# Masked cross attention by key: the mask added by an identity matmul on TensorE instead of by VectorE

## The chip, the cores and the metric

The kernel is written in Bass for one NeuronCore of a Trainium2 chip and runs as one launch on that core. The metric is the device time of the launch in microseconds (us), as the median of several runs. Engines are named TensorE (PE, with PEld for its weight loads), VectorE (DVE), ScalarE (ACT), GpSimd (POOL) and SyncE (SP).

## The reference, cut to what matters

A network of eight blocks runs over x, 16 batches of 256 tokens of width 256, each block with a layer norm ahead and a residual sum behind. The block that the change touches is the third cross attention, with a mask over 77 context tokens:

```python
def _L2_xattn_ref(q, k, v, W_q, W_k, W_v, W_o, mask):
    # 16 heads of 16; q: layernorm(x), k = v = ctx_1024 (16, 77, 256)
    ...
    scores = jnp.einsum('bhqd,bhkd->bhqk', Q, K) / jnp.sqrt(jnp.float32(DK))
    scores = jnp.where(mask, scores, jnp.float32(-1000000000.0))
    attn = jax.nn.softmax(scores, axis=-1)
    out = jnp.einsum('bhqk,bhkd->bhqd', attn, V)
    ...
    return out @ W_o
```

The mask has the shape 1 x 1 x 256 x 77 and is the same for every batch and head. All arithmetic is fp32.

## The kernel before

The program runs stage by stage; the stage in question is L2x. `cross` (L1088 and following) builds two streams with `tiled_stream` (L733), each with its own four PSUM banks A, Bb, C, Db (banks 0 to 3 and 4 to 7). Stream x handles the batches 2i + x, so eight rounds i do the 16 batches. The same function without a mask, and with biases on queries, keys, values and output, makes the cross attention of the last stage (L3x), later in the same program: where a line has two forms, L2x takes the `masked` one and L3x the other.

A batch goes through two generators. `..._scores`: the query matmuls (L865), the scores with tokens on the partitions in two token blocks (`by_token_pe`, L812), from which VectorE takes each token's maximum for each head (`maxima_dve`; for L2x it first adds the mask with L1035 and then reduces with L1042), and a transposition of the negated maxima (L880, copied by ScalarE in L948). `..._values`: the scores once more with the 77 keys on the partitions (`by_key_pe`), once for each half c of the heads; there each of the four banks holds two heads by 256 tokens. The product of keys and queries (L823, contraction over 32 rows, four row tiles side by side, one to a bank) is followed by a product that adds the negated maxima (L826, same shape). In L2x VectorE then adds the mask (`fillT`, 77 x 256, zero or minus 2 to the 100th) while it moves each bank to SBUF (L1061, four to a half), and one ScalarE activation does the exponential of the whole half in place (L957). In L3x ScalarE reads each bank itself (L961, four to a half). `mix_pe` multiplies by the values and by ones (L842, L847), VectorE takes the reciprocal of the sums (L1069) and multiplies (L1072), and TensorE does the output projection (L901). Before it stand the values of the next batch (L794), behind it the transpositions of its normed tokens (L803).

The order on each engine is fixed by the program: `both` lets stream 1 (leading) and stream 0 (following) take turns, one `yield` at a time, and stream 1 is half a round ahead. One round of TensorE is, in this order: half c0 by key of stream 1, queries of stream 0; half c1 of stream 1, token block 0 of stream 0; mix of stream 1, token block 1 of stream 0; keys, values, output of stream 1, maxima of stream 0; and the same eight turns with the streams exchanged. Every engine works through its queue in order and waits on semaphores: `free` waits until a bank's previous content is taken, `ready` until it is written, `taken` until its present content has been read.

The names that the change touches: `by_key_pe` (L817), `mix_pe` (L831), `act_values` (L951), `dve_values` (L1052), the semaphore link E (`El`, L756) between the exponential and the mix, `ident` (an identity matrix in SBUF) and `fillT`, which the stage makes once at its start (L1143, L1154).

Of the kernel before, what the change touches and what calls it, by code (L numbers as in the profile page):

```python
# [6 lines left out]
ALU = mybir.AluOpType  # L7
ACT = mybir.ActivationFunctionType
AXIS_X = mybir.AxisListType.X

P = 128
# [3 lines left out]
TOK = 256  # L15
NT = TOK // P
S2 = 77
H = 16
HD = D // H
# [112 lines left out]
def program(nc, a, out, nb, stages, ctx):  # L132
# [17 lines left out]
    psum = ctx.enter_context(nc.psum_tensor("psum", [P, 8, 512], F32))  # L150
# [35 lines left out]
    ident = const("ident")  # L186

    def bank(b, n=512, parts=P):
        return psum[0:parts, b, 0:n]
# [32 lines left out]
    def link(name):  # L222
        if name not in links:
            links[name] = Link(sem, name)
        return links[name]
# [88 lines left out]
    for s in stages:  # L314
        for n, after in LOADED_FOR[s].items():
            k = len([x for x in stages if after and STAGES.index(x) <= STAGES.index(after)])
# [416 lines left out]
    def tiled_stream(s, x, area, steps, n, X_of, context_of, done, masks=None):  # L733
# [4 lines left out]
        biased, masked = s != "L2x", s == "L2x"  # L738
        wt = W[s]
        fill, fillT = masks or (None, None)  # L740
        f = front[x]
        c0 = 4 * x
# [9 lines left out]
        plan_uses(s, n, {c0: "T Q S0 S1 P0 P1 O", c0 + 1: "V S0 S1 P0 P1 D", c0 + 2: "S0 S1 N P0 P1 Y",  # L752
                         c0 + 3: "c K S0 S1 P0 P1"},
                  **{f"context{x}": "c", f"Kd{x}": "K", f"mixed{x}": "r0 r1 r2", f"summed{x}": "r0 r1 r2",
                     **({f"E{x}": "c0 c1", f"shown{x}": "j0 j1"} if masked else {})})
        El, Kdl, context_l, mixed, summed, shown = (link(f"{k}{x}") for k in ("E", "Kd", "context", "mixed", "summed", "shown"))  # L756

        def free(eng, b, i, use):
            eng.wait_ge(b.free, b.n(s, i, use))
# [1 line left out]
        def ready(eng, b, i, use):  # L761
            eng.wait_ge(b.ready, b.n(s, i, use) + 1)

        def taken(eng, b, i, use):
            eng.wait_ge(b.free, b.n(s, i, use) + 1)
# [51 lines left out]
        def by_key_pe(pe, i, c):  # L817
            for r in range(4):
                free(pe, banks[r], i, f"P{c}")
            for e in range(2):  # L820
                for r in range(4):
                    g = slice(32 * r, 32 * r + 32)
                    pe.matmul(psum[0:S2, c0 + r, e * TOK:(e + 1) * TOK], Kd[g, c, e, :], QT[g, c, :], start=True, stop=False)  # L823
                for r in range(4):
                    g = slice(32 * r, 32 * r + 32)
                    ins = pe.matmul(psum[0:S2, c0 + r, e * TOK:(e + 1) * TOK], select[g, 2 * c + e, :], nmT[g, :],  # L826
                                    start=False, stop=True)
                    if e:
                        ins.then_inc(banks[r].ready, 1)

        def mix_pe(pe, i):  # L831
            free(pe, A, i, "O")
            free(pe, Bb, i, "D")
            for c in range(KD):
                if masked:
                    pe.wait_ge(El.ready, El.n(s, i, f"c{c}") + 1)
                else:
                    for r in range(2, 4):
                        taken(pe, banks[r], i, f"P{c}")
                for e in range(2):  # L840
                    for r in range(4):
                        ins = pe.matmul(psum[32 * r:32 * r + 32, c0, c * TOK:(c + 1) * TOK], V[:, 8 * c + 2 * r + e, :],  # L842
                                        PT[:, c, r, e, :], start=e == 0, stop=e == 1)
                        if c and e:
                            ins.then_inc(A.ready if r == 3 else mixed.ready, 1)
                    for r in range(4):
                        ins = pe.matmul(psum[32 * r:32 * r + 32, c0 + 1, c * TOK:(c + 1) * TOK], halves_of_ones[0:S2, e, :],  # L847
                                        PT[:, c, r, e, :], start=e == 0, stop=e == 1)
                        if c and e:
                            ins.then_inc(Bb.ready if r == 3 else summed.ready, 1)  # L850
# [99 lines left out]

        def act_values(act, i, more):  # L951
            for c in range(KD):
                if masked:
                    for r in range(4):
                        taken(act, banks[r], i, f"P{c}")
                    p = PT[:, c].rearrange("p r e t -> p (r e t)")
                    act.activation(p, p, ACT.Exp, scale=HD ** -0.5).then_inc(El.ready, 1)  # L957
                else:
                    for r in range(4):
                        ready(act, banks[r], i, f"P{c}")  # L960
                        act.activation(PT[:, c, r].rearrange("p e t -> p (e t)"), bank(c0 + r, parts=S2), ACT.Exp,  # L961
                                       scale=HD ** -0.5).then_inc(banks[r].free, 1)
                yield
            if more:
                context_act(act, i + 1)
            yield
            if more:
                keys_act(act, i + 1)
                hT_act(act, i + 1)
            yield  # L970
# [82 lines left out]
        def dve_values(dve, i, more):  # L1053
            step = steps[0]
            if more:
                f.ln_stats(dve, s, i + 1, step, X_of(i + 1))
            for c in range(KD):
                if masked:
                    for r in range(4):
                        ready(dve, banks[r], i, f"P{c}")  # L1060
                        dve.tensor_tensor(PT[:, c, r], bank(c0 + r, parts=S2).rearrange("p (e t) -> p e t", e=2),  # L1061
                                          fillT.unsqueeze(1).broadcast_to([S2, 2, TOK]), ALU.add).then_inc(banks[r].free, 1)
                if c and more:
                    apply_dve(dve, i + 1, False)
                yield
            dve.wait_ge(summed.ready, summed.n(s, i, "r2") + 1)
            dve.wait_ge(mixed.ready, mixed.n(s, i, "r2") + 1)
            ready(dve, Bb, i, "D")
            dve.reciprocal(rden.rearrange("p a b -> p (a b)"), bank(c0 + 1)).then_inc(Bb.free, 1)  # L1069
            ready(dve, A, i, "O")  # L1070
            taken(dve, Bb, i, "D")
            dve.tensor_tensor(OT.rearrange("p a b -> p (a b)"), bank(c0), rden.rearrange("p a b -> p (a b)"),  # L1072
                              ALU.mult).then_inc(A.free, 1)
            yield
            if more:
                values_dve(dve, i + 1)
            ready(dve, C, i, "Y")
            xt = X_of(i).rearrange("p t d -> p (t d)")
            dve.tensor_tensor(xt, bank(c0 + 2), xt, ALU.add).then_inc(C.free, 1)
            taken(dve, C, i, "Y")  # L1080
            if biased:
                dve.tensor_tensor(X_of(i), X_of(i), row(s + "_bo").unsqueeze(1).broadcast_to([P, NT, D]),
                                  ALU.add).then_inc(done, 1)
            else:
                dve.memset(pad[:, x:x + 1], 0.0).then_inc(done, 1)
            yield
# [2091 lines left out]
```

## Time and profile before

| what | us |
|---|---|
| median of 3 runs | 5727.61 (5725.47 to 5730.0) |
| the profiled execution's own time | 5729.7 |
| its span in the trace | 5727.9 |
| the masked stage L2x, from about 3838 to 4246 | 408 |
| TensorE busy in that stage | 314.83 |
| VectorE busy in that stage | 285.88 |
| ScalarE busy in that stage | 105.63 |

### The profile page before, as it was taken

The page shows a single profiled execution, that of the slowest core. Times are in us where ns is not written, and L with a number is a line of the kernel's source. Part 1 is how long each engine was busy: PE and PEld are TensorE (multiplying, and loading weights), DVE is VectorE, ACT ScalarE, POOL GpSimd, SP SyncE. Part 2 cuts the span into 40 slices and gives each one's busy share as a digit, 9 for nine tenths or more (in the row PEclk, how much of TensorE's full clock was granted, in tenths as well). Part 3 has the DMA queues.
Part 4 walks back from the last instruction along what each step waited for, and adds up shares of the span by engine and source line. Part 5 has one row for each costly group of instructions (what it writes and reads, how often), then busy time and mean ns, then how long its engine had stood idle before and what let it go on. Part 6 is the DMA issues. An engine that isn't in the chain of part 4 may idle for free.

```text
span 5727.9 us, 70981 instructions
## 1 busy us (share of the span) xinstructions
PE 4573.3 (80%) x24260; PEld 3396.0 (59%) x24260; DVE 2555.1 (45%) x6046; ACT 1993.6 (35%) x4023; POOL 964.8 (17%) x822
## 2 busy tenths in 40 slices
PE   5878787878677888888888888878767778769997
PEld 4656565656555656666666666655545555567665
DVE  3565656565633443443344344337752235442113
ACT  2444444444433343343343433422222223212221
POOL 1121212121201212211121221110000000031004
PEclk7888888888877988889898888988878889869999
DMA  2000000000020000000000000010000010211113
GB/s 94 1 1 1 1 1 1 1 1 1 0 72 2 1 1 1 1 1 1 1 1 1 1 1 1 1 54 4 3 0 0 0 48 3 68 67 49 47 46 104
DMA packets 73839, 97.58 MB, mean 17 GB/s; under 512 B 8044, under 2 KB 62336, under 8 KB 73472
## 3 DMA queue, kind: packets, MB, share of 16 engines
q1 hardware_dynamic: 63648, 74.08, 3.9%
q0 software_dynamic: 6144, 16.79, 0.9%
q10 hardware_dynamic: 3808, 3.67, 0.2%
q8 instruction: 133, 2.18, 0.2%
q14 instruction: 106, 0.87, 0.1%
HBM read 63.31 MB, written 31.20 MB: 16 GB/s over the span
## 4 chain that ended last, share of the span: by engine, by line
issue 51%; PE 27%; POOL 10%; DVE 9%; ACT 3%; DMA 0%; DVEq 0%; POOLq 0%; SPq 0%; ACTq 0%; another core or an unknown queue 0%
PE psum L1880 4%; POOL arena L2410 4%; POOL arena L2825 3%; PE psum L2728 2%; PE psum L1895 2%; DVE arena L1069 2%; PE psum L1852 1%; PE psum L901 1%; PE psum L2739 1%; PE psum L842 1%; PE psum L847 1%; POOL arena L2021 1%; PE psum L823 1%; DVE arena L1061 1%; POOL arena L613 1%
## 5 line engine op out<-in xcount | busy, mean ns | idle before, releaser
L2616 PE MATMUL psum<-arena,hT 128*128 128x512 f32 x768 | 375.5, 642 | 63.3 <-ACT hT L2751 63.3
L2728 PE MATMUL psum<-arena 128*128 128x256 f32 (+1 forms) x1536 | 402.0, 420 | 29.9 <-ACT arena L2795 29.9
L370 POOL TENSOR_TENSOR rstd<-variance,minus_half 128x2 f32<-128x2 f32 x128 | 91.0, 711 | 1691.1 <-DVE variance L356 1691.1
L2728 PEld LDWEIGHTS psum<-arena 128*128 128x128 f32 (+1 forms) x1536 | 299.9, 201 | 125.7 <-issue 60.4
L472 PE MATMUL psum<-consts,arena 128*77 128x128 f32 x512 | 107.7, 379 | 267.8 <-ACT arena L593 195.9
L2410 POOL TENSOR_TENSOR arena<-arena 128x1024 f32<-128x1024 f32 x128 | 245.2, 1935 | 404.6 <-ACT arena L2346 329.7
L2819 POOL TENSOR_TENSOR small<-small,minus_half 128x16 f32<-128x16 f32 x64 | 209.5, 3274 | 608.6 <-DVE small L2857 608.6
L2773 ACT ACTIVATE arena<-arena,small 128x256 f32<-128x256 f32 (+1 forms) x512 | 225.2, 442 | 235.8 <-DVE small L2895 235.8
L2616 PEld LDWEIGHTS psum<-arena,hT 128*128 128x128 f32 x768 | 155.1, 210 | 242.2 <-issue 237.4
L1880 PE MATMUL psum<-arena 128*128 x568 | 266.9, 592 | 0.0
L472 PEld LDWEIGHTS psum<-consts,arena 128*77 128x77 f32 x512 | 86.6, 211 | 283.8 <-ACT arena L593 205.7
L2257 PE MATMUL psum<-hT,arena 128*128 128x256 f32 x1024 | 242.8, 392 | 0.9 <-DVE arena L2427 0.9
L2903 DVE TENSOR_TENSOR arena<-psum,small 128x512 f32<-128x512 f32 x64 | 44.3, 692 | 407.8 <-PE psum L2672 236.4
L2938 DVE SCALAR_TENSOR_TENSOR arena<-psum,cols,arena 128x256 f32<-128x256 f32 x192 | 88.7, 480 | 305.6 <-ACT arena L2804 160.6
L2257 PEld LDWEIGHTS psum<-hT,arena 128*128 128x128 f32 x1024 | 202.0, 200 | 30.4 <-DVE arena L2427 1.3
L2469 DVE SCALAR_TENSOR_TENSOR arena<-arena,small 128x1024 f32<-128x1024 f32 x96 | 194.3, 2024 | 3.4
L2739 PE MATMUL psum<-arena 128*128 128x256 f32 (+1 forms) x768 | 190.7, 393 | 0.7 <-DVE arena L2938 0.7
L2460 DVE SCALAR_TENSOR_TENSOR arena<-arena,small 128x1024 f32<-128x1024 f32 x128 | 180.7, 1411 | 20.1 <-ACT arena L2356 20.1
L2825 POOL TENSOR_TENSOR arena<-arena 128x256 f32<-128x256 f32 x256 | 189.1, 768 | 0.0
L2627 PE MATMUL psum<-consts,arena 128*128 128x128 f32 x512 | 86.0, 322 | 119.7 <-DVE arena L2870 119.7
L2168 DVE TENSOR_TENSOR arena<-psum,arena 128x512 f32<-128x512 f32 x71 | 49.1, 692 | 263.7 <-PE psum L1880 263.7
L2277 PE MATMUL psum<-arena,hT 128*128 128x512 f32 x256 | 154.7, 762 | 14.8 <-DVE arena L2427 14.8
(337 smaller groups left out, 10083.9 us busy)
## 6 DMA issues: line engine op xcount, KB each, us to landing
arena<-L_sorted SPq DMA_DIRECT2D x71, 128.0 KB, 2.1
L_sorted_out<-arena SPq DMA_DIRECT2D x71, 128.0 KB, 1.7
L_sorted<-arena SPq DMA_DIRECT2D x17, 512.0 KB, 6.5
arena<-in_ctx SPq DMA_DIRECT2D x64, 77.0 KB
arena<-in_L3f_g SPq DMA_DIRECT2D x9, 512.0 KB, 7.0
arena<-in_L3f_u SPq DMA_DIRECT2D x9, 512.0 KB, 7.8
arena<-in_L3f_d SPq DMA_DIRECT2D x9, 512.0 KB, 8.7
out<-X SPq DMA_DIRECT2D x16, 256.0 KB, 2.6
```

The costliest lines, as they stand in the source:

```text
L472: ins = pe.transpose(psum[0:S2, c0 + g % 2, q * P:(q + 1) * P], Pj[j][:, g * GRP + q, :], ident)
L1880: ins = pe.matmul(bank(b), slotsT[t % 2][:, k, :], arena[:, bass.ds(at + (q * KD + k) * FF3, FF3)], start=k == 0, stop=k == KD - 1)
L2257: ins = pe.matmul(psum[:, b, q * TOK:(q + 1) * TOK], wt[n][:, k, m * P:(m + 1) * P], hT[:, k, :], start=k == 0, stop=k == KD - 1)
L2410: pool.tensor_tensor(S[hh], x, y, ALU.add).then_inc(S_l.ready, 1)
L2460: dve.scalar_tensor_tensor(E[hh % 2], S[hh].rearrange("p a b -> p (a b)"), thr[:, j, hh:hh + 1], E[hh % 2], ALU.is_ge, ALU.mult).then_inc( ...
L2469: dve.scalar_tensor_tensor(G[j], E[hh % 2], rz[:, j, hh:hh + 1], G[j], ALU.mult, ALU.add, accum_out=left[:, j, 0:1] if last else None).the ...
L2616: ins = pe.matmul(bank(c0 + c), hT[:, k, j * P:(j + 1) * P], wt["wqkv"][:, k, c * INNER:(c + 1) * INNER], start=k == 0, stop=k == KD - 1)
L2728: ins = pe.matmul(psum[0:M, c0 + c, 0:TOK], wt["w1"][:, k, at + m * P:at + m * P + M], hsT[:, k, :], start=k == 0, stop=k == KD - 1)
L2739: ins = pe.matmul(psum[:, c0, j * D:(j + 1) * D], hid[0:M, m, j * P:(j + 1) * P], wt["w2"][0:M, m, :], start=m == 0, stop=m == NHC - 1)
L2773: ins = act.activation(Pj[j][:, hh, :], Pj[j][:, hh, :], ACT.Exp, scale=QK_SCALE, bias=nmax[:, j, hh:hh + 1], accum_out=den[:, j, hh:hh + 1])
L2819: pool.tensor_tensor(rn[:, j, :], ssq[:, j, :], minus_half[:, 0:2 * WH], ALU.pow).then_inc(rn_l.ready, 1)
L2825: ins = pool.tensor_tensor(other[j][:, c, :, a_], qk[j][:, c, :, b_], sin["ab".index(l)][n][:, j, a_].unsqueeze(1).broadcast_to([P, WH, HA ...
```

## The change

In the masked stage `by_key_pe` issues four more matmuls ahead of each group of four: the mask `fillT` (77 rows, 256 tokens) times a 77 x 77 identity, one product to each bank, as the first of three that accumulate there. VectorE's four additions to a half (L1061) are gone. ScalarE no longer does one exponential of 77 x 2048 in place but, as in L3x, four of 77 x 512 from the banks, and each frees its bank. `mix_pe` waits on the banks instead of the link E, which is no longer used.

```diff
@@ by_key_pe
             for e in range(2):
+                if masked:
+                    for r in range(4):
+                        pe.matmul(psum[0:S2, c0 + r, e * TOK:(e + 1) * TOK], ident[0:S2, 0:S2], fillT, start=True, stop=False)
                 for r in range(4):
                     g = slice(32 * r, 32 * r + 32)
-                    pe.matmul(psum[0:S2, c0 + r, e * TOK:(e + 1) * TOK], Kd[g, c, e, :], QT[g, c, :], start=True, stop=False)
+                    pe.matmul(psum[0:S2, c0 + r, e * TOK:(e + 1) * TOK], Kd[g, c, e, :], QT[g, c, :], start=not masked, stop=False)
@@ mix_pe
-                if masked:
-                    pe.wait_ge(El.ready, El.n(s, i, f"c{c}") + 1)
-                else:
-                    for r in range(2, 4):
-                        taken(pe, banks[r], i, f"P{c}")
+                for r in range(2, 4):
+                    taken(pe, banks[r], i, f"P{c}")
@@ act_values
-                if masked:
-                    for r in range(4):
-                        taken(act, banks[r], i, f"P{c}")
-                    p = PT[:, c].rearrange("p r e t -> p (r e t)")
-                    act.activation(p, p, ACT.Exp, scale=HD ** -0.5).then_inc(El.ready, 1)
-                else:
-                    for r in range(4):
-                        ready(act, banks[r], i, f"P{c}")
-                        act.activation(PT[:, c, r].rearrange("p e t -> p (e t)"), bank(c0 + r, parts=S2), ACT.Exp,
-                                       scale=HD ** -0.5).then_inc(banks[r].free, 1)
+                for r in range(4):
+                    ready(act, banks[r], i, f"P{c}")
+                    act.activation(PT[:, c, r].rearrange("p e t -> p (e t)"), bank(c0 + r, parts=S2), ACT.Exp,
+                                   scale=HD ** -0.5).then_inc(banks[r].free, 1)
@@ dve_values
-                if masked:
-                    for r in range(4):
-                        ready(dve, banks[r], i, f"P{c}")
-                        dve.tensor_tensor(PT[:, c, r], bank(c0 + r, parts=S2).rearrange("p (e t) -> p e t", e=2),
-                                          fillT.unsqueeze(1).broadcast_to([S2, 2, TOK]), ALU.add).then_inc(banks[r].free, 1)
```

TensorE in the loop of L2x, from stream 1's queries (L865) over half c0 by key of stream 0 to stream 1's first token block (L812). Before:

```order
L865 MATMUL psum<-hT,arena 128x256 x4
L765 REGISTER_ALU
L823 MATMUL psum<-arena 77x256 x4
L826 MATMUL psum<-arena,consts 77x256 x4
L823 MATMUL psum<-arena 77x256 x4
L826 MATMUL psum<-arena,consts 77x256 x4
L869 REGISTER_ALU
L759 REGISTER_ALU x4
L812 MATMUL psum<-arena 128x154 x8
```

With the change, where L823 is the mask's product, and L826 and L829 are the two old ones:

```order
L865 MATMUL psum<-hT,arena 128x256 x4
L765 REGISTER_ALU
L823 MATMUL psum<-small,consts 77x256 x4
L826 MATMUL psum<-arena 77x256 x4
L829 MATMUL psum<-arena,consts 77x256 x4
L823 MATMUL psum<-small,consts 77x256 x4
L826 MATMUL psum<-arena 77x256 x4
L829 MATMUL psum<-arena,consts 77x256 x4
L869 REGISTER_ALU
L759 REGISTER_ALU x4
L812 MATMUL psum<-arena 128x154 x8
```

Nothing else moved: eight full products stand in each half by key, four ahead of each packed group, with the same neighbours.

ScalarE in the same loop, half c0 of stream 1 (banks 4 to 7) and the copies of stream 0's queries (L942), with what each row waits for. Before:

```order
L765 REGISTER_ALU [waits bank5_free]
L765 REGISTER_ALU [waits bank6_free]
L957 ACT_TABLE_LOAD
L957 ACTIVATE arena<-arena 77x2048 [waits bank7_free]
L762 REGISTER_ALU
L942 ACTIVATE arena<-psum 128x256 [waits bank0_ready]
```

With the change:

```order
L955 ACT_TABLE_LOAD
L955 ACTIVATE arena<-psum 77x512 [waits bank4_ready]
L762 ISA
L955 ACTIVATE arena<-psum 77x512 [waits bank5_ready]
L762 REGISTER_ALU
L955 ACTIVATE arena<-psum 77x512 [waits bank6_ready]
L762 REGISTER_ALU
L955 ACTIVATE arena<-psum 77x512 [waits bank7_ready]
L762 REGISTER_ALU
L942 ACTIVATE arena<-psum 128x256 [waits bank0_ready]
```

The exponentials now wait for TensorE (ready) instead of for VectorE (free), and the load of the exponential's table stands ahead of every wait on banks, where before it stood behind the waits on banks 4 to 6.

## Rows read from the trace of the kernel before

**Rows 1.** Sums by stretch: stretch, length; busy by engine (records), granted clock, DMA.

```profile
3838.00:4246.00 408.00, 314.83 (x3136) 207.89 (x3136) 285.88 (x478) 105.63 (x151) 22.45 (x32) 0.81 0.05 15
4092.50:4140.15 47.65, 37.27 (x394) 24.62 (x393) 35.73 (x61) 13.40 (x19) 2.79 (x4) 0.86 0.01 3
4713.00:4751.00 38.00, 30.97 (x395) 21.91 (x394) 21.66 (x40) 14.47 (x31) 2.79 (x4) 1.00 0.01 4
4872.40:4913.30 40.90, 33.87 (x395) 23.82 (x393) 21.60 (x40) 14.46 (x31) 2.79 (x4) 0.92 0.01 4
```

**Rows 2.** VectorE's timeline, L2x: stream 0's reciprocals that open and close five rounds.

```profile
3950.54 3.36 DVE L1069 RECIPROCAL arena<-psum 128x512 f32<-128x512 f32 x1 [2.23 <-PE psum L847]
...
4187.87 3.36 DVE L1069 RECIPROCAL arena<-psum 128x512 f32<-128x512 f32 x1 [2.23 <-PE psum L847]
```

**Rows 3.** Groups by line, 3830 to 4260 us: busy, mean ns; idle before, releasers.

```profile
L1061 DVE TENSOR_TENSOR arena<-psum,small 77x512 f32<-77x512 f32 x128 | 79.3, 679 | 41.8 <-PE psum L826 40.9
L957 ACT ACTIVATE arena<-arena 77x2048 f32<-77x2048 f32 x32 | 61.2, 1912 | 78.4 <-DVE arena L1061 78.4
...
L1042 DVE TENSOR_REDUCE arena<-arena 128x16 f32<-128x1232 f32 x32 | 46.0, 1436 | 4.3 <-DVE arena L1035 0.2
```

**Rows 4.** Timeline, one L2x round: start, duration; idle before and who ended it.

```profile
4101.16 0.67 PE L823 MATMUL psum<-arena 32*77 32x256 f32 x8
...
4103.06 1.99 PE L865 MATMUL psum<-hT,arena 128*128 128x256 f32 x8
...
4105.43 1.28 ACT L957 ACT_TABLE_LOAD   x1 [3.56 <-DVE arena L1061]
...
4120.69 0.60 PE L803 MATMUL psum<-consts,h 128*128 128x128 f32 x4
...
4122.17 1.89 PE L865 MATMUL psum<-hT,arena 128*128 128x256 f32 x8
...
4123.99 0.67 PE L823 MATMUL psum<-arena 32*77 32x256 f32 x8
...
4125.98 2.48 DVE L1061 TENSOR_TENSOR arena<-psum,small 77x512 f32<-77x512 f32 x4 [1.61 <-PE psum L826]
...
4128.49 1.91 ACT L957 ACTIVATE arena<-arena 77x2048 f32<-77x2048 f32 x1 [3.73 <-DVE arena L1061]
...
4128.51 0.67 PE L823 MATMUL psum<-arena 32*77 32x256 f32 x8 [2.03 <-DVE arena L1061]
```

**Rows 5.** Sums by stretch, columns as in Rows 1, where the clock falls in that round.

```profile
4128.50:4134.30 5.80, 3.59 (x68) 2.58 (x72) 5.54 (x10) 2.00 (x2) 0.00 (x0) 1.00 0.00 0
4134.30:4140.15 5.85, 5.54 (x51) 2.25 (x44) 3.49 (x8) 1.81 (x1) 0.00 (x0) 0.50 0.00 0
4140.15:4147.50 7.35, 6.42 (x21) 4.80 (x20) 4.47 (x3) 1.04 (x4) 0.70 (x1) 0.50 0.07 21
```

**Rows 6.** Timeline of one round of the unmasked twin L3x, all engines.

```profile
4713.03 3.36 DVE L1069 RECIPROCAL arena<-psum 128x512 f32<-128x512 f32 x1 [2.82 <-PE psum L847]
...
4719.62 0.67 PE L823 MATMUL psum<-arena 32*77 32x256 f32 x8
...
4720.34 1.28 ACT L961 ACT_TABLE_LOAD   x1
...
4721.64 2.04 ACT L961 ACTIVATE arena<-psum 77x512 f32<-77x512 f32 x4
...
4723.73 0.67 PE L823 MATMUL psum<-arena 32*77 32x256 f32 x8 [0.22 <-ACT arena L961]
...
4725.71 2.04 ACT L961 ACTIVATE arena<-psum 77x512 f32<-77x512 f32 x4 [1.31 <-PE psum L826]
...
4726.84 0.64 PE L842 MATMUL psum<-arena 77*32 77x256 f32 x8 [0.62 <-ACT arena L961]
...
4730.69 3.36 DVE L1069 RECIPROCAL arena<-psum 128x512 f32<-128x512 f32 x1 [2.82 <-PE psum L847]
...
4751.01 3.36 DVE L1069 RECIPROCAL arena<-psum 128x512 f32<-128x512 f32 x1 [2.82 <-PE psum L847]
```

More of the change, by code:

```diff
@@ L754, in tiled_stream @@
                   **{f"context{x}": "c", f"Kd{x}": "K", f"mixed{x}": "r0 r1 r2", f"summed{x}": "r0 r1 r2",
-                     **({f"E{x}": "c0 c1", f"shown{x}": "j0 j1"} if masked else {})})
-        El, Kdl, context_l, mixed, summed, shown = (link(f"{k}{x}") for k in ("E", "Kd", "context", "mixed", "summed", "shown"))
+                     **({f"shown{x}": "j0 j1"} if masked else {})})
+        Kdl, context_l, mixed, summed, shown = (link(f"{k}{x}") for k in ("Kd", "context", "mixed", "summed", "shown"))
         def free(eng, b, i, use):
```

## The prediction, on record before the result was known

> **What bounds the kernel now.** I read the sums by stretch first, to see how much of the time the touched stage holds: L2x is 408 of 5727.9 us, with TensorE busy 77% and VectorE 70% [rows 1]. Neither is full, so the question is which wait ends last. Eight rounds do the stage; stream 0's reciprocals open and close a round, and five of them take 4187.87 - 3950.54 = 237.33 us, 47.47 us a round [rows 2]. The timeline of a round then shows a chain that hops from engine to engine [rows 4]: a half by key starts on TensorE at 4123.99, VectorE's four mask additions start at 4125.98 (1.99 later) and take 2.48, and only then may TensorE start the next half, at 4128.51, because the additions are what frees the banks; TensorE had stood idle 2.03 us for them. ScalarE's exponential starts at 4128.49, also behind them. So the additions lie on the path, and taking them away is worth something. What takes their place lies on the path too.
>
> The program holds a second look at the same work: L3x runs the same function with the same tiles, without the mask, with ScalarE reading the banks. Its round goes from reciprocal to reciprocal in 4751.01 - 4713.03 = 37.98 us [rows 6] at full clock, and 40.90 us in a later one at a mean granted clock of 0.92 [rows 1]. The changed L2x is this twin plus the mask's products. The whole forecast is built on that.
>
> **What the change removes.** 128 additions of 679 ns, four to a half, four halves to a round, so 4 x 2.48 = 9.92 us of VectorE a round [rows 3, 4]; with them the single exponential of 1.91 us behind them [rows 3], replaced by four that take 2.04 us together and start when TensorE is done [rows 6]. From the start of one half to the start of the next on the same stream is 4.52 us now (4123.99 to 4128.51) [rows 4] and 4.11 in the twin (4719.62 to 4723.73) [rows 6]: the freeing of the banks gets only 0.41 us faster. The larger gain is behind the last half: in the twin the mix may start 1.13 us after the first exponential does (4725.71 to 4726.84), and no longer waits for additions and then an exponential. The load of the exponential's table, 1.28 us, which now starts when ScalarE is already late for it (4105.43, behind a wait for the additions) [rows 4], stands ahead of the waits as in the twin (4720.34, while TensorE still works on the half) [rows 6]; with a longer half on TensorE it is covered entirely, so I cost it at nothing. VectorE's other waits: the additions were queued between the maxima and the layer norm, and nothing there gets later. In L2x the maxima take one reduction of 1.44 us more than in the twin [rows 3]. They start once stream 0's token block is done, just behind stream 1's second half by key, and the reciprocal follows that half by 4730.69 - 4725.71 = 4.98 us at least, of which the twin's own maxima fill a part; the extra 1.44 us are hidden by the rest. With that cover gone they would cost at most 1.44 us twice a round.
>
> The removed part as a whole: 47.47 - 37.98 = 9.49 us a round at full clock. Part of this is the clock itself. In the L2x round TensorE waits for VectorE, the granted clock falls to 0.50 at about 4134.3 after a stretch in which TensorE was busy 3.59 of 5.80 us, and stays there over mix, values and output [rows 5].
>
> **What it adds.** Four matmuls ahead of each group, two groups to a half: 8 a half, 32 a round, 256 in all. The mask has 77 rows and the identity 77 columns, so they fit no 32-row tile and can't run side by side as the old products do. The nearest row is the query block, four fp32 matmuls of 128x256 in eight records: it starts at 4122.17 and the packed products behind it at 4123.99, 1.82 us for four full matmuls and the passage to packed ones [rows 4]; the 77 rows instead of 128 make no difference that a row suggests, the 256 tokens that stream through are the same. The upper bound is the 1.99 us that such a block spans to its modelled end [rows 4]. So a half gets 2 x 1.82 = 3.64 to 2 x 1.99 = 3.98 us. The passage from packed to full products is seen once: the half by key of 32 records starts at 4101.16 and the full ones behind it at 4103.06 [rows 4], 1.90 us, which leaves little for the passage. I take 3.70. For the range below, overlap between full and packed products could save 0.2 us a half.
>
> The rule of the Trainium skill that speaks against this edit is in "TensorEngine Tiling (Array Packing)", Key Properties: changing the tiling mode drains TensorE. The rows just read agree in kind, and put the drain at a tenth or two of a microsecond; each half gets up to four such changes, and by a drain of 0.2 us each the sum would rise by no more than 0.8 x 4 x 8 = 26 us.
>
> Do the 3.70 us lie on the path? TensorE's idle times in the twin come behind each half (waits for the exponentials at 4723.73 and 4726.84 [rows 6]); they start when the half's last product is done, so a longer half shifts them and doesn't fill them. The exponential, the freeing of the banks, the next half, the mix, the reciprocal: all follow in series. Nothing that waited for VectorE in the twin is hidden behind the mask's products either. All four halves of a round count: 4 x 3.70 = 14.80 us.
>
> **The sum.** A round at full clock becomes 37.98 + 14.80 = 52.78 us, against 47.47: 5.31 more, 8 x 5.31 = 42.5 us for the stage. If the clock falls as it does in the twin's later rounds, 40.90 - 37.98 = 2.92 us a round come on top, 65.9 us in all. TensorE is busier than in the twin ((30.97 + 14.80) / 52.78 = 87% against 81%), but its idle spots around the reciprocals are the same as there. I take half of the loss: 37.98 + 14.80 + 1.46 = 54.24 us a round, 6.77 more, 8 x 6.77 = 54.2 us. The first and the last round, where one stream's neighbours are missing, I count as the others. No other stage changes: the weights of later stages wait for other stages' ends, and no DMA is moved. The profiled execution took 5729.7 us with 1.8 outside its span; it becomes 5729.7 + 54.2 = 5783.9, and as it lies 2.1 above the median of the runs shown, the forecast is 5782 us, 0.9% slower.
>
> **Rivals.**
> (a) The busier TensorE holds the full clock. Then the time is 5727.6 + 42.5 = 5770. For it: the twin's round at 1.00 [rows 1]. Against: the same twin's later rounds at 0.92 [rows 1], with the same waits. By the Trainium skill's "TensorE: Matmul & The Clock Gate", Loop structure matters more than you think, matmuls issued back to back keep the clock up, which favours this rival; the twin's later rounds don't bear it out in full.
> (b) The clock falls in every round, 65.9 us, 5794; and where it also lies over four of the mask's matmuls, at half speed, another 1.85 us a round, 15 us, 5808. Against: in L2x the falls came after waits that the change removes [rows 5].
> (c) Faster: the product with the identity goes through TensorE in one pass, as the transpositions do, which use the same identity and leave one record to a block instead of two: four of 128 tokens are x4 at 4120.69 [rows 4]. Then a half gets 8 matmuls in half the time, 1.85 us, a round is 37.98 + 7.40 = 45.38 us, and the time is 5727.6 - 8 x 2.09 = 5711. The point from which it decides is (47.47 - 37.98) / 4 = 2.37 us a half. Against: it is issued as an ordinary matmul, and only transpositions show one record.
> (d) No change, 5728: a half gets 2.37 us by chance, for instance because 77 rows and columns stream faster than the 128x128 row. Nothing shows that.
>
> **How the numbers follow.** Forecast, 5765 to 5790 around 5782: 0.55. Rival (a), 5762 to 5775: 0.20. Rival (b), 5790 to 5808: 0.17. Rival (c): 0.05, (d): 0.03. The range leaves (c) and (d) out. Its low end is (a) with 0.2 us less a half, 5770 - 0.2 x 4 x 8 = 5764, and 2 us for the first and last round; its high end is (b) with most of the half-speed mask products. A measurement of this kernel can tell about 0.2%, 11.5 us, from no change: faster 0.05, same 0.03, slower 0.92.
>
> **What would show it.** In the changed trace: rounds of about 53 to 56 us between stream 0's reciprocals; 3.6 to 4.0 us more from a half's first matmul to its first exponential (1.99 now); L823 records x512 at about the full block's pace, two to a product; the table load ahead of its wait; VectorE's busy time down by 79 us and its waits for L847 longer; a granted clock in the stage above 0.81. The prediction is wrong in its size if a mask product leaves one record or runs beside others, and in its sign only if a half grows by less than 2.37 us.

## The result, and the profile after

| | before | after |
|---|---|---|
| median, us | 5728.36 (5725.47 to 5730.0, 4 runs) | 5832.2 (5824.19 to 5833.46, 4 runs) |
| the profiled execution's own time | 5729.7 | 5831.5 |
| its span | 5727.9 | 5829.6 |
| L2x, from the copy of the mask (L1154) to the next stage's first maximum | 410.6 | 510.7 |
| mean of the seven rounds between stream 0's reciprocals | 48.2 | 60.2 |

The ratio is 1.0179, with a 95% interval of 1.0161 to 1.0197: 1.8% slower, nearly twice what was forecast, and above the range. L2x grew by 100.1 of the span's 101.7 us. What lies ahead of it is 0.9 us shorter and what lies behind it 2.6 us longer, so the difference is in L2x. From here on "the stage" is the length of the table's fourth row; the sums by stretch go from 3838 to about its end.

The page of the changed kernel, first lines:

```profile
span 5829.6 us, 71878 instructions
...
PE 4703.7 (81%) x24772; PEld 3474.4 (60%) x24772; DVE 2478.0 (43%) x5918; ACT 1997.3 (34%) x4119; POOL 965.6 (17%) x822
```

Groups by line of the changed kernel, 3830 to 4360 us: busy and mean ns, then idle before and the releasers.

```profile
L823 PE MATMUL psum<-small,consts 77*77 77x256 f32 x512 | 138.4, 418 | 16.3 <-ACT arena L955 14.7 <-ACT arena L948 1.5
...
L955 ACT ACTIVATE arena<-psum 77x512 f32<-77x512 f32 x128 | 65.4, 590 | 190.6 <-PE psum L829 190.6
```

L1061 of [rows 3] is gone, and the exponentials (L955, four where L957 was one) wait for TensorE instead of VectorE, 190.6 us in all where L957 had waited 78.4. VectorE is busy 2478.0 us, 77 less than before (2555.1), and the mask's products are there in the number foreseen: 256 products, x512 records, two to a product. Nothing is wrong with the count of the work. The sums by stretch say where the time is; columns as in [rows 1], first the stage, then a short round and a long one of stream 0:

```profile
3838.00:4345.00 507.00, 438.36 (x3648) 280.76 (x3648) 209.61 (x347) 109.26 (x247) 21.91 (x32) 0.85 0.04 11
4035.89:4092.68 56.79, 49.71 (x459) 32.65 (x457) 26.43 (x45) 13.77 (x31) 2.79 (x4) 0.94 0.01 3
4153.55:4217.15 63.60, 57.00 (x457) 35.91 (x456) 26.43 (x45) 13.76 (x31) 2.79 (x4) 0.82 0.01 2
```

TensorE is busy 86% of the stage, against 77% in [rows 1], and the clock's mean rose from 0.81 to 0.85. Yet two rounds with the same instructions differ by 6.8 us, the longer one at the lower clock. The seven rounds take 63.7, 57.4, 56.8, 60.9, 63.6, 56.0 and 63.0 us: the shortest is 56.0, and the forecast had 54.24. A fall of the clock lengthens every record under it, so part of the higher busy share is the clock's and not the products'.

The timeline of the changed kernel holds the same half by key at both clock levels. First at full clock, start, duration, idle before and its releaser:

```profile
4100.66 1.89 PE L823 MATMUL psum<-small,consts 77*77 77x256 f32 x8
...
4101.47 1.28 ACT L955 ACT_TABLE_LOAD   x1
4102.48 0.67 PE L826 MATMUL psum<-arena 32*77 32x256 f32 x8
...
4103.51 1.95 PE L823 MATMUL psum<-small,consts 77*77 77x256 f32 x8
4105.39 0.67 PE L826 MATMUL psum<-arena 32*77 32x256 f32 x8
...
4106.51 2.04 ACT L955 ACTIVATE arena<-psum 77x512 f32<-77x512 f32 x4 [3.76 <-PE psum L829]
...
4199.41 1.95 PE L823 MATMUL psum<-small,consts 77*77 77x256 f32 x8 [1.59 <-ACT arena L955]
...
4203.06 3.70 PE L823 MATMUL psum<-small,consts 77*77 77x256 f32 x8
...
4208.70 2.04 ACT L955 ACTIVATE arena<-psum 77x512 f32<-77x512 f32 x4 [9.35 <-PE psum L829]
...
4209.88 1.08 PE L842 MATMUL psum<-arena 77*32 77x256 f32 x8 [0.17 <-issue]
...
4217.15 3.36 DVE L1058 RECIPROCAL arena<-psum 128x512 f32<-128x512 f32 x1 [4.22 <-PE psum L847]
...
4222.35 3.41 PE L901 MATMUL psum<-arena 128*128 128x256 f32 x8
...
4226.03 1.89 PE L823 MATMUL psum<-small,consts 77*77 77x256 f32 x8
```

From a half's first matmul to its first exponential it is 5.85 us at full clock (4100.66 to 4106.51), where [rows 4] has 1.99: 3.86 us more. The table load at 4101.47 waits for nothing, as foreseen. In a later round TensorE first waits 1.59 us for ScalarE's exponentials of the half before, and about 2 us into the half that follows, behind its first four mask products, the clock falls: the next eight records of L823 take 3.70 us in place of 1.89, the half 9.29 us (4199.41 to 4208.70), and the mix, from 4209.88 to the reciprocal at 4217.15, 7.27. Sums of those stretches in the changed kernel:

```profile
4193.00:4199.40 6.40, 4.82 (x58) 2.88 (x56) 1.56 (x4) 2.04 (x4) 0.00 (x0) 1.00 0.00 0
4199.40:4208.47 9.07, 9.06 (x49) 4.96 (x53) 2.24 (x4) 0.00 (x0) 0.00 (x0) 0.62 0.00 0
4208.47:4217.15 8.68, 8.51 (x86) 4.52 (x79) 3.07 (x6) 2.04 (x4) 0.00 (x0) 0.50 0.00 0
4217.15:4226.00 8.85, 8.05 (x28) 6.11 (x27) 4.58 (x4) 1.04 (x4) 0.70 (x1) 0.53 0.07 18
```

After an idle time of 1.59 us TensorE works without a pause, 9.06 of 9.07 and 8.51 of 8.68 us, and the clock falls to 0.50 and stays there until the output's full matmuls (L901). Each wait is short; what follows it runs at half speed for some 24 us.

By the Trainium skill's "TensorE: Matmul & The Clock Gate", Loop structure matters more than you think, matmuls kept back to back stay at the full clock. These rows differ: behind the one wait of 1.59 us TensorE had no idle spot worth naming for 17.75 us, and the clock was 0.62 and 0.50. Here the measurement decides.

### The profile page after: what moved, and what is told of

Same layout as the page of the kernel before. It is cut to its first block, busy times and chain, and to the rows that moved or that the text cites. A ratio compares the mean times of both kernels' runs of the same rounds, so it can differ in the third digit from the quotient of the medians.

```text
span 5829.6 us, 71878 instructions
## 1 busy us (share of the span) xinstructions
PE 4703.7 (81%) x24772; PEld 3474.4 (60%) x24772; DVE 2478.0 (43%) x5918; ACT 1997.3 (34%) x4119; POOL 965.6 (17%) x822
## 4 chain that ended last, share of the span: by engine, by line
issue 49%; PE 30%; POOL 10%; DVE 7%; ACT 3%; DMA 0%; POOLq 0%; SPq 0%; ACTq 0%; DVEq 0%; another core or an unknown queue 0%
PE psum L1869 4%; POOL arena L2399 4%; POOL arena L2814 3%; PE psum L2717 2%; PE psum L823 2%; PE psum L1884 2%; DVE arena L1058 2%; PE psum L901 1%; PE psum L826 1%; PE psum L1841 1%; PE psum L2728 1%; PE psum L842 1%; ACT arena L955 1%; PE psum L847 1%; POOL arena L2010 1%
## 5 line engine op out<-in xcount | busy, mean ns | idle before, releaser
L955 ACT ACTIVATE arena<-psum 77x512 f32<-77x512 f32 x256 | 130.7, 590 | 233.6 <-PE psum L829 233.5
```

## The experiments

The two theories: **work**, the products cost more than 3.70 us a half, and **clock**, they cost about that and the rest is TensorE at 1.2 GHz. The rivals to the second within it are what holds the clock down: the waits, or the products themselves with their 77 of 128 rows. The recorded expectations use letters: theory A says that the missed time comes with the products, at half speed where the clock is low; rival B says that it lies in the removal; theory C says that TensorE's short waits bring the clock down.

**E1, the additions gone and nothing in their place.**

```diff
-                if masked:
-                    for r in range(4):
-                        pe.matmul(psum[0:S2, c0 + r, e * TOK:(e + 1) * TOK], ident[0:S2, 0:S2], fillT, start=True, stop=False)
```

> The changed kernel with the eight mask products of each half by key left out and nothing in their place, so the output lacks the mask in the second set of scores. It prices the removal alone: VectorE's additions gone, ScalarE reading the banks. Theory A (removal gains what the twin stage promised; the 50 us that were missed come from the products, half speed and all): rounds of 38 to 41 us, 5665 to 5690 us in all. Rival B (the stage without its additions is slower than its unmasked twin, and the missed time is in the removal): rounds of 44 us or more, 5705 us or more.

Measured: 5664.63 us against 5732.24, ratio 0.9887 (0.9871 to 0.9904). The stage is 340.7 us, 69.9 less than before, and its seven rounds take 37.6 to 41.1 us, theory A's 38 to 41 and not rival B's 44 or more. The kernel leaves the mask out of the second set of scores.

**E2, the mask's products added and the additions kept** (in the kernel before).

```diff
+                if masked:
+                    for r in range(4):
+                        pe.matmul(psum[0:S2, c0 + r, e * TOK:(e + 1) * TOK], ident[0:S2, 0:S2], fillT, start=True, stop=False)
```

> The kernel before with the mask products of the change put in and VectorE's additions kept: the mask counts twice, which leaves the result as it is. It prices the addition alone. By full-clock block lengths alone (3.9 us a half, as between the first matmul and the first exponential in the changed trace) it would be 5728 + 8 x 15.6 = 5853 us. Theory A says more than that, since TensorE at half clock takes twice as long for them: 5870 to 5910. Rival B (products cost their full-clock length and no more) says 5845 to 5860.

Measured: 5886.55 us, ratio 1.0272 (1.0255 to 1.0289); stage 562.0. So the products cost 151.4 us on the kernel before and 170.0 on E1 (340.7 to 510.7), where the forecast's 4 x 3.70 x 8 = 118.4 would do at full clock. The removal is worth 51.3 us beside the products (562.0 to 510.7) and 69.9 without them. This is in theory A's 5870 to 5910; products at their full-clock length alone would have given 5845 to 5860. The removal by itself went much as foreseen (8 x 9.49 = 75.9), though beside the products it brings less; the added part is what was too small.

**E3, products for one of the two groups of a half.**

```diff
-                if masked:
+                if masked and not e:
```

> The changed kernel with the mask products only for the first token-group e = 0 of each half (four in place of eight), so half of the output lacks the mask by key. If the price is linear in the number of products, it lies midway between e1 and the changed kernel, near 5755. Theory A, with a clock that falls more when the products are there, allows a bend: under 5740 if few products still let the clock come back, over 5770 if the fall is caused by any of them.

Measured: 5736.35 us, ratio 1.0012 (1.0003 to 1.0022); stage 415.0. The middle between E1 and the change would be 5748 (the recorded 5755 is off). Half of the output lacks the mask by key. The first half of the products costs 74.3 us of stage, the second 95.7. The sums by stretch, E1 and E3:

```profile
3838.00:4174.00 336.00, 262.94 (x3136) 189.23 (x3136) 208.12 (x343) 109.54 (x247) 21.59 (x31) 0.94 0.05 16
```

```profile
3838.00:4250.00 412.00, 338.88 (x3392) 234.12 (x3392) 210.33 (x348) 109.21 (x247) 22.44 (x32) 0.91 0.04 13
```

The clock falls with every product added, 0.94, 0.91, 0.85, though each makes TensorE busier (78, 82 and 86%). By the means, 2 x (1 - 0.94) x 336 = 40 us of E1's stage stand at half clock, 2 x (1 - 0.91) x 412 = 74 of E3's and 2 x (1 - 0.85) x 507 = 152 of the change's. That is the first sign against the forecast's step.

**E5, the same product over all 128 rows**, the mask's lower 51 rows zero.

```diff
-                        pe.matmul(psum[0:S2, c0 + r, e * TOK:(e + 1) * TOK], ident[0:S2, 0:S2], fillT, start=True, stop=False)
+                        pe.matmul(psum[0:S2, c0 + r, e * TOK:(e + 1) * TOK], ident[:, 0:S2], fillT, start=True, stop=False)
```

> The changed kernel with the mask's product over 128 rows in place of 77 (the rows beyond 77 are zeros times the rest of the identity). The same stream of 256 tokens and the same result. If rows don't count for the length, a block of four stays at 1.82 to 1.92 us at full clock. If the clock falls because the products use too little of the array, the rounds get shorter than the changed kernel's 60.2 us, towards 54, and the time towards 5785. If only waits make it fall, it stays at 5832.

Measured: 5800.7 us against 5730.62, ratio 1.0123 (1.0106 to 1.014); stage 478.5. The instructions are as many and as long, and the stage is 32 us shorter. Group and sum of E5:

```profile
L823 PE MATMUL psum<-small,consts 128*77 128x256 f32 x512 | 128.1, 395 | 16.4 <-ACT arena L955 14.9 <-ACT arena L948 1.5
```

```profile
3838.00:4314.00 476.00, 401.49 (x3648) 265.63 (x3648) 210.78 (x352) 109.12 (x247) 22.44 (x32) 0.92 0.04 12
```

The idle time ahead of L823 is the same as in the changed kernel (16.4 us); only the clock differs, 0.92 against 0.85, and with it the mean record, 395 against 418 ns. Multiplying 51 more rows by zero makes the kernel faster. So the number of rows that a product uses bears on the clock, and "work" can't explain the difference. It isn't all of it: the rounds are 56.2 us on average, between the 54 of the one expectation and the 60.2 of the other.

**E6, TensorE's waits filled.** Three full matmuls whose result nobody reads (a later product overwrites it) stand in each of the two waits: stream 0's for the exponentials between its halves, and both streams' for the reciprocal ahead of the values. **E9** has only the second, **E10** only the first.

```diff
+        def keep_busy(pe, n, out):
+            for _ in range(n):
+                pe.matmul(out, wt["wq"][:, 0, 0:P], wt["wk"][:, 0, :], start=True, stop=True)
@@ by_key_pe
+            if masked and c and x == 0:
+                free(pe, A, i, f"P{c}")
+                keep_busy(pe, 3, bank(c0, 256))
@@ ahead of values_pe
+                if masked:
+                    free(pe, C, i, "Y")
+                    keep_busy(pe, 3, bank(c0 + 2, 256))
```

> The changed kernel with TensorE kept at work in two of its waits: three full 128x128 by 256 matmuls (1.3 us at full clock) ahead of the next batch's values, while VectorE takes the reciprocal, and three in stream 0's wait for its exponentials before the second half by key; they write banks that nothing reads before they are overwritten. Theory C (TensorE's short waits make the granted clock fall, and the half-clock stretches cost the missed 6 us a round): the clock in the stage rises from 0.85 to over 0.95 and the rounds fall from 60.2 to 54 or 55 us, 5780 to 5795 us in all, although work was added. Rival (the waits are not what lowers the clock, or the half-clock stretches lie in waits anyway): 5832 us or more.

> The changed kernel with only the first of e6's two additions: three full matmuls ahead of the next batch's values, in the wait for VectorE's reciprocal. Theory C without a favourite among the waits: part of e6's 50 us comes back, 5795 to 5815 us. If the half-clock stretches are all set off by the wait for the exponentials, it stays near 5832; if all by the wait for the reciprocal, it reaches 5782.

> The changed kernel with only the second of e6's additions: three full matmuls in stream 0's wait for its exponentials ahead of the second half by key. The counterpart of e9: 5795 to 5815 us if both waits set off their own stretch; e9 and e10 together may get back more than e6 if either alone were enough.

The kernel before took 5730.62 us beside E6 and 5731.67 beside E9 and E10.

| | median, us | ratio (95%) | stage, us | mean round, us |
|---|---|---|---|---|
| change | 5832.2 | 1.0179 (1.0161 to 1.0197) | 510.7 | 60.2 |
| E9, the reciprocal's wait | 5822.21 | 1.0154 (1.0139 to 1.017) | 503.1 | 58.8 |
| E10, the exponentials' wait | 5798.43 | 1.0113 (1.0097 to 1.0128) | 477.5 | 55.6 |
| E6, both | 5782.35 | 1.009 (1.0073 to 1.0107) | 463.5 | 53.6 |

Sums of E6, one round between stream 0's reciprocals and the stage:

```profile
4050.00:4103.60 53.60, 50.47 (x476) 33.79 (x474) 26.34 (x45) 13.88 (x31) 2.80 (x5) 1.00 0.01 3
3838.00:4298.00 460.00, 416.40 (x3780) 277.57 (x3780) 209.43 (x348) 109.65 (x247) 22.45 (x32) 0.95 0.04 13
```

Its timeline, stream 0's filled wait and the half behind it, to the round's end and the next:

```profile
4062.93 1.56 PE L819 MATMUL psum<-arena 128*128 128x256 f32 x6
4064.39 1.95 PE L830 MATMUL psum<-small,consts 77*77 77x256 f32 x8
...
4070.30 2.04 ACT L965 ACTIVATE arena<-psum 77x512 f32<-77x512 f32 x4 [5.97 <-PE psum L836]
...
4075.35 3.36 DVE L1068 RECIPROCAL arena<-psum 128x512 f32<-128x512 f32 x1 [1.33 <-PE psum L854]
...
4128.95 3.36 DVE L1068 RECIPROCAL arena<-psum 128x512 f32<-128x512 f32 x1 [1.33 <-PE psum L854]
```

More work, and 50 us less. All seven rounds take 53.6 us, a whole round stands at 1.00, and the stretch behind the wait that took 9.29 us in the changed kernel takes 5.91 (4064.39 to 4070.30), the mix behind it 3.87 (4071.48, its first product, to 4075.35) instead of 7.27. The clock theory is shown by this: the fillers can do nothing but occupy TensorE, and they give back 510.7 - 463.5 = 47.2 us. The two waits don't simply add: 7.6 and 33.2 us alone, 47.2 together. E9 missed its 5795 to 5815, E10 lies in it.

Where the clock still falls tells the two waits apart. Sums of a round of E9, up to stream 0's second half by key, then the half with the start of its mix, and the rest; then of E10, from a reciprocal of stream 1 to the values, over values and output, and the rest up to the next one:

```profile
3977.92:4020.50 42.58, 38.69 (x339) 26.03 (x337) 20.99 (x36) 11.83 (x27) 2.79 (x4) 1.00 0.01 4
4020.55:4031.50 10.95, 10.78 (x66) 5.95 (x67) 2.38 (x5) 1.18 (x3) 0.00 (x0) 0.57 0.00 0
4031.50:4035.76 4.26, 4.26 (x68) 2.47 (x68) 2.91 (x5) 0.86 (x2) 0.00 (x0) 0.91 0.00 0
```

```profile
4000.55:4004.00 3.45, 1.92 (x27) 1.59 (x25) 3.35 (x1) 0.66 (x3) 0.70 (x1) 1.00 0.00 0
4004.00:4008.00 4.00, 4.00 (x11) 3.07 (x12) 3.73 (x7) 0.00 (x0) 0.00 (x0) 0.57 0.00 0
4008.00:4030.34 22.34, 21.07 (x218) 13.98 (x217) 9.15 (x20) 5.62 (x12) 0.70 (x1) 1.00 0.00 0
4030.34:4055.70 25.36, 22.54 (x214) 14.40 (x211) 10.20 (x18) 7.49 (x16) 1.40 (x2) 1.00 0.02 6
```

In this round of E9 the low clock begins behind the unfilled wait for the exponentials alone, in this one of E10 behind the unfilled wait for the reciprocal alone, and the other falls of both between 3960 and 4210 begin at the same places. One thing stays open: the fillers are full 128x128 products, and E5 shows that rows count. No run put fillers of 77 rows into the waits, or full ones where TensorE is busy anyway, so whether the clock is held by the filled time or by the fillers' rows isn't told apart.

**E7, one 512-column product to a bank** in place of two of 256, four a half and fewer passages between packed and full products.

```diff
+            if masked:
+                for r in range(4):
+                    pe.matmul(bank(c0 + r, parts=S2), ident[0:S2, 0:S2], fillT.unsqueeze(1).broadcast_to([S2, 2, TOK]), start=True, stop=False)
             for e in range(2):
-                if masked:
-                    for r in range(4):
-                        pe.matmul(psum[0:S2, c0 + r, e * TOK:(e + 1) * TOK], ident[0:S2, 0:S2], fillT, start=True, stop=False)
```

> The changed kernel with four mask products of 512 columns (both token groups of a bank at once) in place of eight of 256: the same columns in half the instructions, and one stretch of full products in a half in place of two. If a passage between full and packed products costs 0.1 to 0.2 us, a half gets 0.2 to 0.4 us shorter, 6 to 13 us in all: 5819 to 5826 us. If it costs nothing, 5832.

Measured: 5798.95 us, ratio 1.0122 (1.0105 to 1.0139); stage 482.4, clock 0.90. A half of E7 at full clock:

```profile
4113.84 3.60 PE L822 MATMUL psum<-small,consts 77*77 77x512 f32 x8
...
4119.35 2.05 ACT L955 ACTIVATE arena<-psum 77x512 f32<-77x512 f32 x4 [4.65 <-PE psum L829]
```

5.51 us instead of 5.85, for two passages and four products fewer: at most 0.17 us a passage, and 0.34 x 32 = 11 us for the stage, which is what was expected. Of the 28.3 us that the stage lost, the other 17 weren't expected, and go with the clock (0.85 to 0.90). The passages that the forecast took from [rows 4] were priced about right.

**E4, mask and identity in bf16**, so that a product leaves one record.

```diff
-                        pe.matmul(psum[0:S2, c0 + r, e * TOK:(e + 1) * TOK], ident[0:S2, 0:S2], fillT, start=True, stop=False)
+                        pe.matmul(psum[0:S2, c0 + r, e * TOK:(e + 1) * TOK], ident16[0:S2, 0:S2], fill16, start=True, stop=False)
```

> The changed kernel with the mask and the identity held as bf16, in which zero, one and minus 2 to the 100th are exact; the products still accumulate in fp32 PSUM. If a bf16 product leaves one record of half an fp32 record's length, a half grows by about 0.9 us plus two passages between full and packed products (0.1 to 0.3 us) instead of 3.9. Theory A: rounds of 42 to 45 us, 5685 to 5715 us, faster than both kernels. If the price of the products is in the passages between packed and full products and not in their length, it stays above 5760.

Measured: 5741.64 us, ratio 1.0017 (1.0007 to 1.0026); stage 411.8. Its timeline, a half at full clock, and its sum of one round:

```profile
4094.01 0.60 PE L824 MATMUL psum<-small 77*77 77x256 bf16 x4
...
4097.26 2.04 ACT L956 ACTIVATE arena<-psum 77x512 f32<-77x512 f32 x4 [1.15 <-PE psum L830]
```

```profile
4059.83:4107.61 47.78, 40.70 (x426) 27.86 (x424) 26.43 (x44) 13.76 (x31) 2.79 (x4) 0.89 0.01 3
```

A half is 3.25 us (4094.01 to 4097.26), 1.26 more than before, well under the break-even of 2.37. By that a round is 37.98 + 4 x 1.26 = 43.0 us and the kernel faster, as was expected (5685 to 5715); but five of the seven rounds are 47.8, the one shown at a clock of 0.89. Even the cheap product loses its gain to the clock. **E8** is E4 with E6's fillers:

> The bf16 mask products of e4 together with the added matmuls of e6. At full clock a half is 1.23 us longer than the unmasked twin's, so a round is 37.98 + 4.9 = 42.9 us; e4 took 47.8. Theory C: the added matmuls bring it to 43 to 44.5 us a round, 5690 to 5705 us in all, faster than the kernel before. Rival: 5735 to 5745 us, as e4.

Measured: 5701.47 us, ratio 0.9946 (0.993 to 0.9963); stage 380.3, six rounds of 43.1 us. The 43.0 of the sum comes out once the clock holds.

**E11, the fillers in the kernel before.** The question was whether the clock cost the kernel before as much as the change.

> The kernel before with e6's added matmuls at the same two places (in stream 0's wait for VectorE's additions, and ahead of the values). Its rounds of 47.5 us have 14 us at half clock, over mix, values and output, which I put at 3.9 us a round. Theory C: 5697 to 5715 us, faster than before, and then the change's own price at a steady clock is e6 minus this run, 10 us a round less whatever clock loss is left. If VectorE alone sets the rounds of before, the added matmuls bring nothing: 5728 us or more.

Measured: 5729.24 us, ratio 0.9995 (0.9986 to 1.0004); stage 410.9. Sum of its stage, the wait ahead of its mix, and stream 0's second fillers (L819) with the values behind them:

```profile
3838.00:4246.00 408.00, 333.48 (x3268) 226.19 (x3268) 285.72 (x480) 105.74 (x151) 22.44 (x32) 0.85 0.04 15
```

```profile
4134.67 0.64 PE L849 MATMUL psum<-arena 77*32 77x256 f32 x8 [2.21 <-DVE arena L1071]
...
4143.71 2.85 PE L819 MATMUL psum<-arena 128*128 128x256 f32 x6
4146.35 1.90 PE L794 MATMUL psum<-arena 128*77 128x256 f32 x4
```

The 5697 to 5715 us of theory C didn't come, and this run settles little. The clock rises from 0.81 to 0.85 only, the wait of 2.21 us for the additions isn't filled, and no time is won. The fillers also cost time here: those ahead of the values stand at half clock, 2.85 us in place of 1.50 to 1.56 in E6, and no wait is left between them and the values, where the kernel before had one of 0.93 us. How much the kernel before would win at full clock stays open.

**E12, all of it together**, for a version that beats both kernels: bf16, one 512-column product to a bank, and the fillers.

> All that helped: bf16 mask and identity, four products of 512 columns in a half, and the added matmuls in the two waits. e8's round is 43.1 us; e7 took some 0.3 us off a half besides its effect on the clock. Rounds of 42 us, 5685 to 5697 us in all, the fastest so far.

Measured: 5688.09 us, ratio 0.9926 (0.9913 to 0.994); stage 366.0. Sum of its stage, then its timeline, a half's products between two of stream 0's reciprocals:

```profile
3838.00:4200.00 362.00, 318.88 (x3396) 220.71 (x3396) 208.89 (x346) 109.66 (x247) 22.01 (x32) 0.96 0.05 16
```

```profile
4066.38 3.36 DVE L1069 RECIPROCAL arena<-psum 128x512 f32<-128x512 f32 x1 [1.33 <-PE psum L855]
...
4072.88 1.03 PE L830 MATMUL psum<-small 77*77 77x512 bf16 x4
...
4108.25 3.36 DVE L1069 RECIPROCAL arena<-psum 128x512 f32<-128x512 f32 x1 [1.33 <-PE psum L855]
```

Rounds of 41.87 us, 0.74% faster than the kernel before. The idea of the change is sound where the product is cheap and the waits are filled.

## Why the prediction was wrong

Direction right, size half: +54.2 us foreseen, +101.7 measured in the span, and 5832 lies 24 us above even the 5808 of rival (b), the longest time named.

**What held.** L2x runs like L3x plus the products; E1's stage shows the removal (69.9 us, with 75.9 in the sum by the twin). The halves follow in series, the table load is covered, two records stand for each product, VectorE gives up 77 us (79 foreseen) and waits longer for L847 (52.5 us before its reciprocals instead of 27.9), the other stages move by no more than 3 us, and the clock's mean is above 0.81.

**The term of 3.70 us a half** was slightly small. E6's round at full clock gives (53.60 - 37.98) / 4 = 3.90, inside the bounds of 3.64 to 3.98. The difference is 0.20 x 4 x 8 = 6.4 us. With E6's ends of the stage (the part outside the seven rounds), which are 14.9 us longer than before instead of 5.3, the change at a clock held in the loop costs 463.5 - 410.6 = 52.9 us, not 42.5.

**The step that failed is "I take half of the loss"**, the clock's term: 1.46 us a round, 11.7 in all. The runs show 47.2 (E6 against the change), 5.9 a round, four times the term. Half was a choice between two rivals and comes from no row. Two reasonings led to it, and both fell:
- The loss was read off the twin, 2.92 us, as if the clock took a fixed sum from a round. It takes half the speed of whatever stands behind the wait. In the twin a half by key has only its packed products there; with the change it has eight full products as well, all on the path, and the long round shown has four of them at half clock. That is 9.29 - 5.85 = 3.4 us for the half, 7.27 - 3.87 = 3.4 for the mix, and the other 3.2 of the 63.60 - 53.60 = 10.0 us that a long round has over E6's lie over values and output behind the two reciprocals, where L901's eight records take 2.86 and 3.12 us in place of 1.89.
- Busier was taken to mean a better clock. TensorE did get busier (77 to 86%), and the mean rose from 0.81 to 0.85, yet the time at half clock stayed the same: 2 x (1 - 0.81) x 408 = 155 us before, 2 x (1 - 0.85) x 507 = 152 after. After, in the long round, it lies over all but the first 2 of 17.75 us of a half by key and the mix, hardly with a pause, and everything waits for that. Before, [rows 5] have it over the mix too, but the half by key that starts at 4128.51 was over before the clock fell, at about 4134.3; how much it cost there in all, E11 left open. E1 shows the direction plainly: without the products the clock is 0.94, and some 40 us stand at half clock. The removal took most of the low clock away, and the products brought it back.

**Rival (b)** had the mechanism, with a chance of 0.17, and an upper end of 5808. It counted four of the round's 32 products at half speed, and so many are hit in the long round shown (3.70 us from 4203.06, where the first four take 1.95); beside them it allowed the twin's 2.92 us a round, and the rest of that half, the mix, and values and output lose more. Against it stood "in L2x the falls came after waits that the change removes". The change does remove the waits for the additions, but leaves others: the one of 1.59 us for the exponentials is followed by the long stretch at half clock, and the fillers in that place give back 33 us (E10). Not told apart are the wait and the products' 77 rows behind it, as E5 gives back 32 us with every wait left as it was; nor why rounds of one kernel differ (56.0 to 63.7 us).

**Rival (c)** was rightly held to be unlikely as the change stands, and its price was near: E4's block, 1.26 us a half where (c) had 1.85 and the break-even 2.37. But its time didn't come (5741.64, against 5711), since the clock took the rest.

**The drain** between packed and full products, which the Trainium skill's "TensorEngine Tiling (Array Packing)", Key Properties warns of, is small if it is there: at most 0.17 us for a passage by E7, which can't tell it from the cost of the four products that went with it.

## What to carry to other kernels

Where an edit puts work on a TensorE that is on the path, price it at both clock levels from rows of the kernel, and ask what stands behind each of TensorE's remaining short waits: that is what a fallen clock will slow, new work included. A mean granted clock doesn't tell this: it rose here, as foreseen, and the clock's price was still four times what was allowed for it. When a TensorE edit disappoints, fill its waits with matmuls that nobody reads: it is a few lines, and where the granted clock of the loop then stands at 1.00, as in E6, it tells the price of the work from the price of the clock. Where the clock stays low, as in E11, it tells little.

## What was not expected of the hardware

- The clock stayed at 0.50 while TensorE was busy 8.51 of 8.68 us; it was back in a stretch of full 128x128 matmuls.
- The rows that a product uses matter: 77 rows 0.85 and 5832 us, 128 rows with zeros 0.92 and 5801 us, with record counts and waits the same.
- Extra matmuls of 1.56 us in short waits (1.59 us is the one shown) lower the time, 5832 to 5782 us.
- In E4 the clock stayed at 0.50 for 62 us, from within the last of E4's seven rounds over the stage's end (at 4244) into the next stage, while TensorE was busy a good half of the time:

```profile
4206.00:4268.00 62.00, 34.56 (x176) 18.44 (x177) 25.87 (x38) 6.35 (x11) 1.39 (x2) 0.50 0.00 1
```
